# An output layer computed by chunks of 512 nodes beside the last gated step

### What does this kernel compute?

```python
for _ in range(5):
    ...
    r = sigmoid(a @ r_W.T + r_b)
    z = sigmoid(a @ z_W.T + z_b)
    h_hat = tanh(concat([a_in, a_out, r * state]) @ h_W.T + h_b)
    state = (1.0 - z) * state + z * h_hat
out = tanh(state @ o1_W.T + o1_b) @ o2_W.T + o2_b
x = x + out
```

### What does the change do?

The output layer is cut into chunks. On TensorE the hidden sums of chunk 0 stand between hg 2 and hg 3 of the last step; after hg 3 come the hidden sums of chunk 1, the output tiles of chunk 0, the hidden sums of chunks 2 and 3, and the other tiles. The hidden sums use two banks (6 and 7) in turn where they had eight, and the tiles four banks (0 to 3) where they had two. On ScalarE the tanh and high parts of chunk 0 stand after the new state of chunk 2, those of chunk 1 after that of chunk 3. On VectorE the low parts of chunk 0 stand between the updates of chunks 2 and 3, and the low parts and additions of the rest alternate by chunk. The tanh results have a buffer of their own.

```diff
@@ -146,6 +146,7 @@
         RG = at(DQ_O, 2 * CH, F32).rearrange("p (b n) -> p b n", b=2)
         SG = at(KD_O + T * D * 4, 3 * K * CH, F32).rearrange("p (b k n) -> p b k n", b=3, k=K)
         HG = at(DQ_O + 8192, 2 * CH, F32).rearrange("p (b n) -> p b n", b=2)
+        OG = at(DQ_O + 12288, 2 * CH, F32).rearrange("p (b n) -> p b n", b=2)
         XF = at(KD_O, T * D, F32).rearrange("p (t d) -> p t d", t=T)
         OB = at(KD_O + T * D * 4, T * D, F32).rearrange("p (t d) -> p t d", t=T)
 
@@ -753,6 +754,28 @@
                 for n in (6, 7):
                     part(step, n, TH, T)
 
+            def output_hidden(c):
+
+                pe.wait_ge(new_hi, ((STEPS - 1) * NC + c + 1) * K)
+                pe.wait_ge(new_lo, ((STEPS - 1) * NC + c + 1) * K)
+                for k2 in range(K):
+                    if c:
+                        pe.wait_ge(o1_act, K * (c - 1) + k2 + 1)
+                    for k in range(K):
+                        for a, b in PARTS:
+                            mm = t_.matmul(PS[:, 6 + k2, :], WO1[:, a, k, k2 * P:(k2 + 1) * P],
+                                           HT[:, b, k, c * CH:(c + 1) * CH], start=(k == 0 and a == b == 0),
+                                           stop=(k == K - 1 and a == 1))
+                    mm.then_inc(o1_mm, 1)
+
+            def output_rows(c):
+
+                pe.wait_ge(o1_lo, K * (c + 1))
+                for t in range(4 * c, 4 * c + 4):
+                    if t >= 4:
+                        pe.wait_ge(o2_x, t - 3)
+                    rows_tensor(PS[:, t % 4, 0:D], QT, WO2, t, D, (ones[:, :], brow)).then_inc(o2_mm, 1)
+
             def step_gates(step, last):
                 def sum_done(n):
                     return step * (K * NC) + (n if step else SUMS[3].index(n)) + 1
@@ -788,6 +811,8 @@
                 hg(2)
                 if not last:
                     part(step + 1, 6, 0, TH)
+                else:
+                    output_hidden(0)
                 hg(3)
 
             first_sums(AT, 3, q_mm[0])
@@ -797,25 +822,15 @@
             step_gates(STEPS - 1, True)
 
 
-            pe.wait_ge(rz_act, STEPS * 4 * NC)
-            pe.wait_ge(h_act, STEPS * K * NC)
-            for n in range(K * NC):
-                c, k2 = n // K, n % K
-                pe.wait_ge(new_hi, ((STEPS - 1) * NC + c + 1) * K)
-                pe.wait_ge(new_lo, ((STEPS - 1) * NC + c + 1) * K)
-                o = slice(k2 * P, (k2 + 1) * P)
-                for k in range(K):
-                    for a, b in PARTS:
-                        mm = t_.matmul(PS[:, n, :], WO1[:, a, k, o], HT[:, b, k, c * CH:(c + 1) * CH],
-                                       start=(k == 0 and a == b == 0), stop=(k == K - 1 and a == 1))
-                mm.then_inc(o1_mm, 1)
+            output_hidden(1)
             pe.wait_ge(bo_hi, 1)
             pe.wait_ge(bo_lo, 1)
-            for t in range(T):
-                pe.wait_ge(o1_lo, K * (t // (CH // P) + 1))
-                if t >= 2:
-                    pe.wait_ge(o2_x, t - 1)
-                rows_tensor(PS[:, t % 2, 0:D], QT, WO2, t, D, (ones[:, :], brow)).then_inc(o2_mm, 1)
+            pe.wait_ge(rz_act, STEPS * 4 * NC)
+            output_rows(0)
+            output_hidden(2)
+            output_hidden(3)
+            for c in range(1, NC):
+                output_rows(c)
 
 
         @block.scalar
@@ -967,6 +982,18 @@
             a_.activation(brow[0:1, 0:D], b_row[0:1, 0:D], ACT.Copy, scale=PR).then_inc(bo_hi, 1)
             act.wait_ge(x_out, 16)
 
+            def output_high(c):
+                for k2 in range(K):
+                    n = K * c + k2
+                    act.wait_ge(o1_mm, n + 1)
+                    if c:
+                        act.wait_ge(o1_lo, n - 1)
+                    a_.activation(OG[:, k2, :], PS[:, 6 + k2, :], ACT.Tanh, scale=1.0 / PR,
+                                  bias=b_col[:, 7 * K + k2:7 * K + k2 + 1]).then_inc(o1_act, 1)
+                    act.wait_ge(o1_act, n + 1)
+                    a_.activation(QT[:, 0, k2, c * CH:(c + 1) * CH], OG[:, k2, :], ACT.Copy, scale=ST)\
+                        .then_inc(o1_hi, 1)
+
             def gates_scalar(step, last):
                 def gates(c):
                     for gate in range(2):
@@ -1020,8 +1047,12 @@
                 rs_high(3)
                 tanh(2)
                 new_high(2)
+                if last:
+                    output_high(0)
                 tanh(3)
                 new_high(3)
+                if last:
+                    output_high(1)
 
             def sums_scalar(step):
                 for i, n in enumerate(range(K * NC) if step else SUMS[3]):
@@ -1033,18 +1064,8 @@
                 sums_scalar(step + 1)
             gates_scalar(STEPS - 1, True)
 
-            act.wait_ge(new_lo, STEPS * K * NC)
-            for n in range(K * NC):
-                c, k2 = n // K, n % K
-                act.wait_ge(o1_mm, n + 1)
-                if n >= 2:
-                    act.wait_ge(o1_lo, n - 1)
-                a_.activation(HG[:, n % 2, :], PS[:, n, :], ACT.Tanh, scale=1.0 / PR,
-                              bias=b_col[:, 7 * K + k2:7 * K + k2 + 1]).then_inc(o1_act, 1)
-                act.wait_ge(o1_act, n + 1)
-                a_.activation(QT[:, 0, k2, c * CH:(c + 1) * CH], HG[:, n % 2, :], ACT.Copy, scale=ST)\
-                    .then_inc(o1_hi, 1)
-
+            output_high(2)
+            output_high(3)
 
 
         @block.vector
@@ -1351,6 +1372,21 @@
                 for i, n in enumerate(range(K * NC) if step else SUMS[3]):
                     sum_vector(i, n, q_mm[0], q_hi[0], q_lo[0], step * (K * NC))
 
+            def output_low(c):
+                for k2 in range(K):
+                    sync(o1_hi, K * c + k2 + 1)
+                    v.scalar_tensor_tensor(QT[:, 1, k2, c * CH:(c + 1) * CH], OG[:, k2, :], ST,
+                                           QT[:, 0, k2, c * CH:(c + 1) * CH], ALU.mult, ALU.subtract)\
+                        .then_inc(o1_lo, 1)
+
+            def output_add(c):
+                if c == 0:
+                    sync(x_back, 16)
+                for t in range(4 * c, 4 * c + 4):
+                    sync(o2_mm, t + 1)
+                    v.scalar_tensor_tensor(OB[:, t, :], PS[:, t % 4, 0:D], 1.0 / PR, XF[:, t, :], ALU.mult, ALU.add)\
+                        .then_inc(o2_x, 1)
+
             def gates_vector(step):
                 def old(k2, c):
 
@@ -1411,6 +1447,8 @@
                 update(1)
                 reset(3)
                 update(2)
+                if step == STEPS - 1:
+                    output_low(0)
                 update(3)
 
             sums_of_step(0)
@@ -1419,17 +1457,11 @@
                 sums_of_step(step + 1)
             gates_vector(STEPS - 1)
 
-            for n in range(K * NC):
-                c, k2 = n // K, n % K
-                sync(o1_hi, n + 1)
-                v.scalar_tensor_tensor(QT[:, 1, k2, c * CH:(c + 1) * CH], HG[:, n % 2, :], ST,
-                                       QT[:, 0, k2, c * CH:(c + 1) * CH], ALU.mult, ALU.subtract)\
-                    .then_inc(o1_lo, 1)
-            sync(x_back, 16)
-            for t in range(T):
-                sync(o2_mm, t + 1)
-                v.scalar_tensor_tensor(OB[:, t, :], PS[:, t % 2, 0:D], 1.0 / PR, XF[:, t, :], ALU.mult, ALU.add)\
-                    .then_inc(o2_x, 1)
+            for c in range(1, NC):
+                output_low(c)
+                output_add(c - 1)
+            output_add(NC - 1)
+
 
 
 def kernel(x, adj, L0_gnn_W_w, L0_gnn_W_b, L0_gnn_a, L1_gnn_W_self, L1_gnn_b_self, L1_gnn_W_nb, L1_gnn_b_nb,
```

### What did one profiled run look like?

The page is one execution under the profiler, slowest core; times in us unless marked ns, Lnnn a source line. Parts: engine busy times, 40 slices in busy tenths (PEclk is TensorE's granted clock), DMA queues, the critical chain, the costliest instruction groups (busy, mean ns, idle before and its releaser), DMA issues.

```text
span 1086.9 us, 17456 instructions
## 1 busy us (share of the span) xinstructions
PE 1033.7 (95%) x7349; PEld 603.5 (56%) x7349; DVE 642.8 (59%) x1138; ACT 472.1 (43%) x643; POOL 30.9 (3%) x52
## 2 busy tenths in 40 slices
PE   3879999999899999999999999999999999999987
PEld 2528989999754754754444444444444444444435
DVE  5597999999951551541486137711683158513784
ACT  5558699999551351451342023301341133212333
POOL 4021100000000000000000000000000000000000
PEclk9999999999999999999999999999999999999999
DMA  8910112211140030052012000210021001200002
GB/s 152 119 62 2 41 40 79 97 62 61 49 74 6 6 73 1 9 135 91 1 25 49 5 1 20 34 25 1 1 40 40 1 1 29 50 1 1 1 1 78
DMA packets 80777, 42.38 MB, mean 39 GB/s; under 512 B 63925, under 2 KB 77626, under 8 KB 79674
## 3 DMA queue, kind: packets, MB, share of 16 engines
q1 hardware_dynamic: 77626, 37.06, 13.5%
q0 software_dynamic: 2304, 4.20, 3.9%
q10 hardware_dynamic: 768, 0.00, 0.0%
HBM read 34.88 MB, written 4.26 MB: 36 GB/s over the span
## 4 chain that ended last, share of the span: by engine, by line
PE 77%; DVE 9%; issue 2%; ACT 1%; DVEq 0%
PE ps L497 36%; PE ps L732 14%; PE ps L728 14%; PE ps L545 5%; PE ps L653 4%; DVE arena L1201 3%; DVE arena L1188 2%; PE ps L629 1%; DVE arena L1131 1%; PE ps L678 1%; PE ps L549 1%; ACT arena L1042 0%; PE ps L685 0%; DVE arena L1137 0%; DVE arena L1172 0%
## 5 line engine op out<-in xcount | busy, mean ns | idle before, releaser
L497 PE MATMUL ps<-arena 128*128 128x512 fp8e4 x1792 | 388.6, 379 | 0.0
L497 PEld LDWEIGHTS ps<-arena 128*128 128x128 f16 x1792 | 175.3, 98 | 210.8
L536 DVE SCALAR_TENSOR_TENSOR arena<-ps,arena 128x512 f16<-128x512 f32 x56 | 38.5, 691 | 267.3 <-ACT arena L530 267.1
L888 ACT ACTIVATE arena<-arena 128x2048 fp8e4<-128x2048 f32 x96 | 183.6, 1991 | 3.2 <-PE ps L653 3.2
L728 PE MATMUL ps<-arena 128*128 128x512 f16 x720 | 175.0, 379 | 0.0
L732 PE MATMUL ps<-arena 128*128 128x512 f16 x720 | 175.0, 379 | 0.0
L530 ACT ACTIVATE arena<-ps 128x512 f16<-128x512 f32 x56 | 33.2, 596 | 272.8 <-PE ps L497 272.8
L653 PE MATMUL ps<-arena 128*128 128x132 f16 x2048 | 127.3, 223 | 6.5 <-DVE arena L1131 6.3
L653 PEld LDWEIGHTS ps<-arena 128*128 128x128 fp8e4 x2048 | 121.7, 99 | 8.3 <-DVE arena L1131 5.9
L1367 DVE SCALAR_TENSOR_TENSOR ps<-degb,vcol,ps 128x512 f32<-128x512 f16 x120 | 89.0, 752 | 60.5 <-PE ps L732 60.3
L728 PEld LDWEIGHTS ps<-arena 128*128 128x128 f16 x720 | 70.4, 98 | 85.0 <-issue 0.2
(11 more groups left out here) (137 smaller groups left out, 749.6 us busy)
## 6 DMA issues: line engine op xcount, KB each, us to landing
arena<-source_scores SPq DMA_DIRECT2D x8, 1024.0 KB, 4.8
arena<-in_adj_t POOLq DMA_DIRECT2D x16, 256.0 KB, 20.1
arena<-in_x SPq DMA_DIRECT2D x2, 1024.0 KB, 7.5
residual<-arena SPq DMA_DIRECT2D x1, 2048.0 KB, 7.7
arena<-residual SPq DMA_DIRECT2D x1, 2048.0 KB, 8.5
out<-arena SPq DMA_DIRECT2D x8, 256.0 KB, 2.2
arena<-arena SPq DMA_TRANSPOSE x112, 2.5
arena<-in_l_r_t SPq DMA_DIRECT2D x3, 256.0 KB, 6.5
```

The costliest lines, as they stand in the source:

```text
L497: mm = nc.tensor.matmul(PS[:, n, :], HN[:, t, s, k * P:(k + 1) * P], adj[:, t, c * CH:(c + 1) * CH], start=(t == 0 and s == 0), stop=(t == ...
L536: nc.vector.scalar_tensor_tensor(QT[:, 1, k, c * CH:(c + 1) * CH], PS[:, n, :], 1.0 / ST, QT[:, 0, k, c * CH:(c + 1) * CH], ALU.mult, ALU. ...
L888: a_.activation(MS[:, n % NM, :], SBC[h % 2], ACT.Relu, scale=BIG, bias=BIGS[:, h, t:t + 1], saturate=False).then_inc(y_act, 1)
```

### What were the times without the change?

| what | us |
|---|---|
| median of three runs (lowest, highest) | 1086.49 (1086.08, 1087.28) |
| the profiled execution: own time / span | 1088.64 / 1086.9 |
| TensorE busy in the span | 1033.7 (95%) |
| VectorE / ScalarE busy in the span | 642.8 / 472.1 |
| output tanh (L1042), mean of one 128x512 | 0.672 |
| output high part (L1045), mean of one | 0.629 |
| output low part (L1425), mean of one | 0.692 |
| the first two output tiles after TensorE's pause, in the chain of waits | 1.65 and 1.43 |

### What was predicted before the run?

TensorE, less its pauses, was taken as the bound: pauses of 3.00 and 3.62 us plus 1.5 us of slow tiles, together 8.1, less a new 1.8 us pause, gain about 6.3 us, giving 1080.3 us (1079.2 to 1082.2).

### What happened to the run time?

Run time went down by 0.5%.

| | us |
|---|---|
| before, median of five (lowest, highest) | 1086.49 (1086.08, 1087.43) |
| changed, median of five (lowest, highest) | 1081.61 (1080.92, 1082.53) |
| ratio, 95% interval | 0.995 (0.9937 to 0.9962) |
| changed, profiled execution: own time / span | 1081.61 / 1079.8 |

The change gains 4.9 us by the medians, with an interval of 4.1 to 6.8 us. The two profiled spans differ by more, 1086.9 - 1079.8 = 7.1 us; the profiled execution of before had itself taken 1088.64 us, 2.1 us over its median, while that of the changed kernel is its kernel's median.

A forecast was written before the change was run, and what follows sets the result against it.

The forecast's parts named there:

- the last update ends 2.7 us later: VectorE's last update, which ended at 1060.3 us before, was forecast to end near 1063.0.
- TensorE pauses for 1.8 us before the third chunk's sums: The sums of chunk 2 wait for bank 6, which ScalarE reads only after the last new state, until about 1063.0 us.
- works without a stop from there on: After that wait, 5.2 us of sums and twelve tiles of 9.2 us on TensorE, ending at 1077.5 us.
- 6.3 was forecast: Gain at the last addition, at 1083.88 us before: 8.1 us of TensorE losses removed, less a new 1.8 us pause.
- The strongest way to slower: The clock stays at its lower level for all 14.4 us behind the new pause, giving 1094.6 us; slower had chance 0.02.
- the 1.5 us for the first tiles at the lower clock: Behind the 3.62 us pause, two tiles take 1.65 and 1.43 us instead of 0.77; the 1.5 us lost counted as gain.
- 6.6 us of pauses: TensorE's idle 3.00 us before the hidden sums and 3.62 us after two output tiles, both counted as removed.
- The four banks for the output tiles: Four tiles of 0.77 us were assumed to follow chunk 1's sums without waiting, up to 1061.2 us.

### Why was the prediction right, and which term was mis-sized?

The direction and the mechanism held. Before, the work behind the last step ran in series: the last update on VectorE, then eight tanh and eight high parts on ScalarE (10 us), then the first additions, then fourteen of the sixteen output tiles on TensorE, which stood idle for 3.00 and 3.62 us meanwhile. The main cause of the gain is that TensorE now has chunk 1's sums and chunk 0's tiles to do while VectorE is in the last update, with chunk 0's sums done before it, so that only 1.66 us of idleness is left there. From the end of the last update to the last addition it was 22.2 us in the second profile of the kernel before and is 14.5 us now; the update itself ends 2.5 us later, which leaves 5.2 us. The number that shows it: with chunk 0's work moved back behind the last step, and everything else as changed, the kernel took 1086.18 us, 0.9996 of before (0.9987 to 1.0005), and the whole gain was gone. The banks are the condition for it (below).

- Forecast steps that held: the last update ends 2.7 us later, TensorE pauses for 1.8 us before the third chunk's sums and works without a stop from there on. The update's low parts ended at 1062.3 us against 1060.3 before, 2.5 us later when the 0.5 us by which this trace runs ahead is added; the pause was 1.66 us. From the start of the low parts of chunk 2's state to the last addition the profiles of before and of the changed kernel differ by 31.44 - 24.88 = 6.6 us, where 6.3 was forecast. That this comes out so near is no confirmation of the sum: both it and the forecast rest on the one profile of before that holds the next term.
- The strongest way to slower, a lower clock behind the new pause: it did not come. The granted clock was 1.00 in all windows around the 1.66 us pause.
- The mis-sized term is the 1.5 us for the first tiles at the lower clock; it was put at 1.5 us of gain, and the median holds 0.5 us of it by the run with unused matmuls below, with 1.4 as the upper end. It was read from one profile, whose execution had taken 1088.64 us, and taken off a median of 1086.49. A second execution of the same kernel, when profiled, had the clock fall behind the first pause instead. There the slow sums (12.21 us in place of 10.52) lay beside ScalarE's chain, the second pause shrank to 1.94 us, and the end came 1.40 us sooner. With unused matmuls in both pauses of the kernel before, so that the granted clock stayed at 1.00 in this stage, the time was 0.9995 of before (0.9987 to 1.0004), a gain of at most 1.4 us: a typical execution doesn't pay the 1.5 us. The sum without it, 6.6 us of pauses less 1.8, is 4.8 us; 4.9 was measured by the medians, and 30.04 - 24.88 = 5.2 us by the distance in the second profile.
- Adding up TensorE's pauses came out right as a balance: TensorE has the same work in both kernels and does the last tiles in both, so its end moves by the idle time that goes, once the pause that is left is known. It gives no price for a single pause: with the first pause alone taken away, by letting the hidden sums start before the step's last tanh, the kernel did not gain 3.0 us but lost 3.2 (1089.79 us). ScalarE's chain of tanh and high parts was the path; the sums ended sooner, the second pause grew to 6.07 us, and the clock fell behind it for four tiles.
- The clock does count, in what the placement is worth: with chunk 0 late, a pause of 4.83 us was followed by 12 sums in 4.41 us in place of 2.75. Filling that pause with unused matmuls brought the kernel from 0.9996 to 0.9974 of before. In the traces the late placement costs 29.71 - 24.88 = 4.83 us, of which the filled pause gives back 1.61 as the clock's share and leaves 3.22.
- The four banks for the output tiles were taken for granted in the forecast. They are as necessary as the placement: with two, TensorE stopped for 6.05 us after two tiles and the kernel took 1088.21 us, 1.0017 of before (1.0008 to 1.0027). What four banks alone would bring in the old order was not run: TensorE could do two more tiles of 0.77 us in the second pause, an estimate of up to 1.5 us.

The Trainium skill says in "TensorE: Matmul & The Clock Gate", Part 1: The HAM clock gate, that the number of matmuls that run at the lower clock at the start of a kernel varies from run to run of one kernel. The traces here show the like in the middle of a kernel: of two profiles of the same program, the 3.00 us pause was followed by a lower clock in one (48 sums in 12.21 us, granted clock 0.66) and not in the other (10.52 us, 1.00). What the case shows beyond the page is that such a drop may fall on the path or beside it.

What stays open: only two executions of the kernel before were profiled, and a third with only its second pause filled, which had the drop behind the first pause like the second one, so how often each form occurs is not known. Part of the spread of its times (1085.2 to 1089.4 us) is not the clock in these pauses, since the kernel with both filled still spread from 1085.52 to 1088.09 us. The profiles show one source: in an earlier layer, near 87 us, the clock fell in four of nine profiles and cost 1.2 us there, the first profile of before among them. Whether that is all of the rest isn't shown. How much of the placement's worth hangs on there being only two banks for the hidden sums wasn't tested either.

### What carries over to other kernels?

Where the last stage is a chain over several engines, cut it into chunks and put the first chunk's work between parts of the stage before, for each engine at a place where it would wait; give the first chunk's results enough banks to stay until the engine that reads them is free. A pause of TensorE that is removed is worth its length only if TensorE is the path there; find that first, because an earlier end beside another engine's chain only makes the next pause longer, and lowers the clock. Before a clock term from one profile enters a sum, compare that execution's own time with the median, and take a second profile: here it was 2.1 us over, and the term, 1.5 us, was not in the median.

### What did the runs show of the hardware?

The same pause of 3.00 us was followed by a lower TensorE clock in two profiles (48 sums in 12.21 us) and not in a third (10.52 us). Behind single pauses of 1.66 and 1.94 us the granted clock stayed at 1.00; pauses of 3.62, 4.83, 6.05 and 6.07 us, one profile each, were followed by matmuls at the lower of the two levels (1.2 GHz in place of 2.4), for 1.4 to 2.8 us of loss. These lengths are no safe limits: two pauses of 1.40 and 0.93 us with nine small matmuls (0.68 us) between them were followed by the lower clock in seven of nine profiles (55 matmuls in 4.76 to 4.97 us in place of 3.34), and a pause of 1.12 us and sixteen small matmuls (0.55 to 0.59 us) in four of nine (32 matmuls in 2.89 to 3.56 us in place of 2.00).

Unused matmuls in a pause kept the full clock (12 sums in 2.75 us in place of 4.41). But in one kernel they ran past the moment when the wait ended and had its third tile 1.3 us late; they had little to keep there, since in the same kernel without them the clock had stayed at 1.00 behind that pause, when it was 1.94 us long.
